# A transformer block on eight cores: later query projection, residuals added by DMA, and a planned order of VectorE's work

## The diff under test

- The second pass's queries are projected after its keys and values, instead of chunk by chunk with them, so xs is loaded twice; its softmax bounds come in two halves (fin P1 and P1 + 1). A projection of keys or queries is spread over two or three blocks in turn, and fillers begin at block 6 instead of 16.
- SyncE issues the first three query loads before the eight stores of xt; the four weight casts are issued one at a time, from the projections of the first pass.
- Squares (for the norm bounds and for relu) go from GpSimd to VectorE.
- Residuals: x is added to the normed tile in SBUF by an accumulating DMA, the sum is stored to out, and the FFN's part is added to out in HBM by a second one. GpSimd adds nothing, and the residual loads and x1_h are gone; T_sb has four buffers instead of two.
- ScalarE's tanh reads the r groups from PSUM, half a tile at a time, and so empties the bank itself; VectorE's copy of them is gone. The temporary of the mix is bf16, in two buffers.
- VectorE's further work is cut into pieces and laid into blocks by plan_pieces with an assumed cost, X, Y and Z first.

```diff
-FB = 16
+FB = 6
...
-    for ch in range(NCH):
-        for r in range(2 * P2):
-            seq.append(("kq", P1 + r % P2, ch, int(r >= P2), m))
-            if pend is not None:
+    for is_q in (0, 1):
+        for ch in range(NCH):
+            for r in range(P2):
+                seq.append(("kq", P1 + r, ch, is_q, m))
+                if pend is not None:
+                    seq.append(("nrm", pend))
+                    pend = None
+                if m % 4 == 3:
+                    pend = m // 4
+                m += 1
+            if not is_q:
+                for it in range(4):
+                    seq.append(("va", ch, it))
+                    seq.append(("vb", ch, it))
+            elif ch % 4 == 3:
                 seq.append(("nrm", pend))
+                seq.append(("fin", P1 + ch // 4))
                 pend = None
-            if m % 4 == 3:
-                pend = m // 4
-            m += 1
-        for it in range(4):
-            seq.append(("va", ch, it))
-            seq.append(("vb", ch, it))
-    seq.append(("nrm", pend))
-    seq.append(("fin", P1))
...
-        if kind in ("kq", "va"):
-            parts = (4, 4)
-        elif kind == "vb":
+        if kind == "vb":
...
-    _who = "a" if _x[1] is None and _x[3] in ("o", "r", "k") else "d"
+    _who = "a" if _x[3] == "r" or (_x[1] is None and _x[3] in ("o", "k")) else "d"
...
-        TH_AT.setdefault(2 * _x[2] + 5, []).append(_x[4:6])
+    if _x[3] == "r" and _x[1] is not None:
+        TH_AT.setdefault(2 * _x[2] + 2, []).append(_x)
...
+PRECAST = {34: "wo", 40: "wr", 46: "wk", 52: "wv"}
...
+COST = {"sq": 0.45, "ksq": 0.45, "os": 1.1, "vs": 1.1, "B": 0.9, "C": 0.8, "C2": 1.4, "D": 0.9,
+        "X": 1.05, "Y": 1.05, "Z": 0.3, "E": 0.9}
+
+
+def pieces(grp):
+    kind = grp[3]
+    if kind == "kq":
+        return [("sq", grp[7], grp[0])]
+    out = []
+    if kind == "k":
+        out.append(("ksq", grp[4], grp[5]))
+    for what in followups(grp):
+        out.append(what)
+        if what[0] == "C":
+            out.append(("C2",) + what[1:])
+    return out
+
+
+def plan_pieces():
+    plan, mixes, queue = [], [], []
+    for b in range(NB + 8):
+        step = (b - 9) % 8 if b >= 9 else 7
+        room = 1.95 - (0.75, 1.1, 1.05, 1.05, 0.55, 0, 0, 0)[step]
+        now = []
+        for grp in ENDS.get(b, ()):
+            if grp[0] is not None and EV_OF[grp[0]][0] == "d":
+                room -= 0.75
+            for what in pieces(grp):
+                if what[0] in ("sq", "ksq"):
+                    now.append(what)
+                    room -= COST[what[0]]
+                elif what[0] in ("X", "Y", "Z"):
+                    mixes.append(what)
+                else:
+                    queue.append(what)
+        for todo in (mixes, queue):
+            while todo and room >= 0.6 * COST[todo[0][0]]:
+                room -= COST[todo[0][0]]
+                now.append(todo.pop(0))
+        plan.append(now)
+    plan[-1] += mixes + queue
+    return plan
+
+
+PLAN = plan_pieces()
...
-    T_sb = [at("T0_sb", D, F32, 172288), at("T1_sb", D, F32, 40960)]
+    T_sb = [at(f"T{i}_sb", D, F32, o) for i, o in enumerate((172288, 40960, 45056, 192512 + 7168))]
...
-    tmp_sb = at("tmp_sb", 512, F32, o6 + 16384)
+    tmp_sb = at("tmp_sb", 1024, BF16, o6 + 16384)
...
     def wait_t_free(e, n):
-        if n >= 2:
-            kind, c, t = T_KIND[n - 2]
+        if n >= 4:
+            kind, c, t = T_KIND[n - 4]
             if kind == "o":
-                e.wait_ge(s_x1, 4 * c + t + 1)
-            elif kind == "v":
-                e.wait_ge(s_res, 4 * c + t + 1)
+                e.wait_ge(s_xn, 4 * c + t + 1)
+                e.wait_ge(d_x1w[n % 4], 16 * T_COUNT[n - 4])
             else:
-                e.wait_ge(s_th, TH_OF[(c, t)])
+                e.wait_ge(d_out[n % 4], 16 * T_COUNT[n - 4])
...
         for n in range(3):
             q_load(n)
+        for ch in range(NCH):
+            e.wait_ge(s_tev, CT * (ch + 1))
+            e.dma_start(out=xt_hbm[ch * 128:(ch + 1) * 128, :],
+                        in_=xall_sb[:, ch * CT * 512:(ch + 1) * CT * 512]).then_inc(d_xt, 16)
...
-        def tanh_tile(c, t):
-            n = T_OF[("r", c, t)]
-            wait_emptied(e, G_OF[("r", c, t, 1)])
+        def gate(g, c, t, ec):
             if c >= 1:
-                e.wait_ge(s_fmm, G_OF[("v", c - 1, t, 1)] + 1)
-                wait_emptied(e, G_OF[("v", c - 1, t, 1)])
-            e.activation(rt_sb[:, t * D:(t + 1) * D], T_sb[n % 2][:], AF.Tanh,
-                         scale=0.5).then_inc(s_th, 1)
+                wait_emptied(e, G_OF[("v", c - 1, t, ec)])
+            e.wait_ge(s_fmm, g + 1)
+            e.activation(rt_sb[:, t * D + ec * 512:t * D + ec * 512 + 512], bank(g), AF.Tanh,
+                         scale=0.5).then_inc(s_fea, 1)
 
         for u in range(NU):
-            for c, t in TH_AT.get(u, ()):
-                tanh_tile(c, t)
+            for g, _, _, _, c, t, ec in TH_AT.get(u, ()):
+                gate(g, c, t, ec)
...
+            tmp = tmp_sb[:, (k % 2) * 512:(k % 2 + 1) * 512]
             e.drain()
-            e.tensor_scalar_mul(tmp_sb[:], xp, mu[1][:, k:k + 1])
+            e.tensor_scalar_mul(tmp, xp, mu[1][:, k:k + 1])
             e.drain()
-            e.scalar_tensor_tensor(dst[:, k * 512:(k + 1) * 512], x, mu[0][:, k:k + 1], tmp_sb[:],
+            e.scalar_tensor_tensor(dst[:, k * 512:(k + 1) * 512], x, mu[0][:, k:k + 1], tmp,
                                    ALU.mult, ALU.add).then_inc(signal, 1)
...
+            if stage == "sq":
+                m, g = c, k
+                p, ch, is_q = KIND_OF[g][1:4]
+                src = qst_at(q_index(p, ch)) if is_q else k_at(p, ch * 512, 512)
+                if m >= 2 * NCH + 4:
+                    e.wait_ge(s_fmm, G_OF[("nrm", m // 4 - 1)] + 1)
+                else:
+                    e.wait_ge(s_pn, m // 4)
+                wait_emptied(e, g)
+                e.tensor_tensor(sq_sb[:, (m % 4) * 512:(m % 4 + 1) * 512], src, src,
+                                ALU.mult).then_inc(s_sq, 1)
+            elif stage == "ksq":
+                f = k
+                i = 8 * c + f
+                k1 = k1r_sb[:, (i % 2) * 512:(i % 2 + 1) * 512]
+                if c >= 1:
+                    e.wait_ge(s_fmm, G_OF[("v", c - 1, 3, 1)] + 1)
+                wait_emptied(e, G_OF[("k", c, f)])
+                e.tensor_tensor(kact_sb[:, f * 512:(f + 1) * 512], k1, k1, ALU.mult).then_inc(s_ksq, 1)
...
-            elif stage == "C":
-                x1 = x3_sb[X3_OF[("o", c, k)] % 2]
+                normed(T_sb[n % 4][:], T_sb[n % 4][:], i, 0).then_inc(s_n3, 1)
+            elif stage in ("C", "C2"):
+                n = T_OF[("o", c, k)]
+                x1 = T_sb[n % 4]
                 d = ln[i % 2]
+                half = 0 if stage == "C" else 1
                 e.drain()
-                e.wait_ge(s_x1, i + 1)
-                for half in range(2):
-                    e.bn_stats(d["st"][:, 6 * half:6 * half + 6], x1[:, 512 * half:512 * half + 512])
-                e.drain()
-                e.bn_aggr(d["mv"][1], d["st"])
-                e.drain()
-                e.tensor_scalar_add(d["ve"][1], d["mv"][1][:, 1:2], EPS).then_inc(s_a4, 1)
+                e.wait_ge(d_acc[n % 4], 16 * T_COUNT[n])
+                e.bn_stats(d["st"][:, 6 * half:6 * half + 6], x1[:, 512 * half:512 * half + 512])
+                if half:
+                    e.drain()
+                    e.bn_aggr(d["mv"][1], d["st"])
+                    e.drain()
+                    e.tensor_scalar_add(d["ve"][1], d["mv"][1][:, 1:2], EPS).then_inc(s_a4, 1)
...
-            for grp in ENDS.get(b, ()):
-                for what in followups(grp)[:1]:
-                    behind(*what)
-            for grp in ENDS.get(b - 1, ()):
-                for what in followups(grp)[1:]:
-                    behind(*what)
+            for what in PLAN[b]:
+                behind(*what)
...
-        for n in ("wo", "wr", "wk", "wv"):
-            e.dma_start(out=wf_hbm[n], in_=wf_h[n]).then_inc(d_wb, 16)
-
-        def x3_load(n):
...
-                n = X3_OF[("o", c, k)]
-                e.wait_ge(d_x3[n % 2], n_dma(n, 2))
+                n = T_OF[("o", c, k)]
                 e.wait_ge(s_n3, i + 1)
-                e.tensor_tensor(x3_sb[n % 2][:], T_sb[T_OF[("o", c, k)] % 2][:], x3_sb[n % 2][:],
-                                ALU.add).then_inc(s_x1, 1)
-                e.wait_ge(s_x1, i + 1)
-                e.dma_start(out=x1_hbm[i * 128:(i + 1) * 128, :], in_=x3_sb[n % 2][:]
-                            ).then_inc(d_x1w[i % 2], 16)
+                e.dma_start(out=T_sb[n % 4][:], in_=x_h[i * 128:(i + 1) * 128, :], accum_op=ALU.add
+                            ).then_inc(d_acc[n % 4], 16)
             elif stage == "C":
+                n = T_OF[("o", c, k)]
                 e.wait_ge(s_a4, i + 1)
```

(133 more changed lines are left out.)

95 lines of the change are left out of this document (27 added, 68 removed).

## What the kernel has to compute

```python
# x: (8, 4096, 1024) float32, 16 heads of 64
def attn(x):                       # on _layernorm(x); then its own layernorm with gamma, beta
    q, k, v = heads(x @ Wq), heads(x @ Wk), heads(x @ Wv)
    scores = einsum('bhqd,bhkd->bhqk', q * scale, k * scale)     # scale = 1/sqrt(sqrt(64))
    return merge(einsum('bhqk,bhkd->bhqd', softmax(scores), v)) @ Wo
def ffn(x):                        # on _layernorm(x)
    x_prev = shift_by_one_token(x)
    xr = mu_r * x + (1 - mu_r) * x_prev
    xk = mu_k * x + (1 - mu_k) * x_prev
    r = sigmoid(xr @ W_r.T)
    return r * (square(relu(xk @ W_k.T)) @ W_v.T)
x = x + _layernorm(attn(_layernorm(x)))
x = x + _layernorm(ffn(_layernorm(x)))
```

## Baseline

| | before |
|---|---|
| median of 3 runs, us | 2667.83 (lowest 2666.21) |
| the profiled execution's own time, us | 2666.83 |
| its span on the slowest core (core 1), us | 2665.3 |
| spans of the eight cores, us | 2640.4 to 2665.3 |
| busy: PE, ACT, DVE, POOL | 2264.8 (85%), 2231.4 (84%), 1376.1 (52%), 564.2 (21%) |
| exp on ScalarE (L646): count, busy, idle before it for PE | 2048, 2108.7, 203.1 |
| residual adds on POOL (L1193, L1213): count, mean | 32 + 32, 2555 and 2536 ns |
| squares on POOL (L1132, L1246): count, mean | 128 + 64, 1055 to 1066 ns |
| load of w2b (second-pass weights): issued at, landing after | 128.2 to 129.3 us, 17.0 to 35.2 us |
| casts of wo, wr, wk, wv to HBM: issued at, landing after | 129.9 to 131.4 us, 53.9 to 111.7 us |
| 1200 to 2480 us: PE fillers (L1051) waiting for DVE T_sb (L796, L799) | 45.7 + 29.1 us |
| DMA x_sb<-x from POOL's queue, median to landing | 6.5 us |

### One profiled run, no edit

One profiled execution on the slowest core, in us unless ns is written; L12 is line 12 of the kernel. 1 busy time (PEld: TensorE's weight loads), 2 busy tenths in 40 slices (PEclk: granted clock), 3 DMA queues, 4 the chain that ended last, 5 costly groups with the idle time before them and its releaser, 6 DMA issues.

```text
span 2665.3 us, 113573 instructions; the slowest of 8 cores (2640.4 to 2665.3 us)
## 1 busy us (share of the span) xinstructions
PE 2264.8 (85%) x47368; PEld 1293.1 (49%) x47368; DVE 1376.1 (52%) x2239; ACT 2231.4 (84%) x2287; POOL 564.2 (21%) x600
## 2 busy tenths in 40 slices
PE   5847999999999987777898898898998988988535
PEld 3424555565555654444455454455454554554313
DVE  6402444444444432226546757657567577568343
ACT  5656999999999999998998898898898988988201
POOL 1201221112111100003013223123133132032333
PEclk9968999999999999999999999999999999999868
DMA  7896011101111020004015225325325234152342
GB/s 191 228 142 95 25 37 37 37 20 38 37 37 34 18 80 26 10 26 129 15 66 165 98 80 161 112 71 160 121 90 154 85 122 145 62 163 103 130 159 95
DMA packets 108174, 240.10 MB, mean 90 GB/s; under 512 B 43168, under 2 KB 75936, under 8 KB 100768
## 3 DMA queue, kind: packets, MB, share of 16 engines
q1 hardware_dynamic: 82304, 134.24, 16.8%
q0 software_dynamic: 25376, 98.60, 13.3%
HBM read 171.98 MB, written 75.50 MB: 93 GB/s over the span
## 4 chain that ended last, share of the span: by engine, by line
PE 60%; DVE 10%; issue 7%; DVEq 7%; ACT 7%; DMA 6%; POOL 3%; ACTq 0%; POOLq 0%; SPq 0%
PE ps L1051 21%; PE ps L1075 15%; PE ps L1092 15%; ACT exp_sb L646 6%; PE ps L1098 6%; DMA x_sb<-x 3%; DVEq L818 2%; DVE tmp_sb L819 2%; DMA q_sb<-qt_h 1%; DVE xr_sb L821 1%; POOL x_sb L1193 1%; DVEq L802 1%; DVE st_sb L804 1%; PE ps L934 1%; DVEq L884 1%
## 5 line engine op out<-in xcount | busy, mean ns | idle before, releaser
L646 ACT ACTIVATE exp_sb<-ps,bias_cols 128x1024 bf16<-128x1024 f32 x2048 | 2108.7, 1230 | 217.3 <-PE ps L1075 203.1
L1092 PE MATMUL ps<-exp_sb,v_sb 128*32 128x256 bf16 x16384 | 762.0, 278 | 44.5 <-issue 30.1
L1075 PE MATMUL ps<-q_sb,k_sb 64*128 64x256 bf16 x8192 | 668.6, 275 | 113.6 <-ACT exp_sb L646 80.7
L1098 PE MATMUL ps<-exp_sb,onesw 128*32 128x256 bf16 x8192 | 589.5, 276 | 4.8 <-issue 4.8
L1075 PEld LDWEIGHTS ps<-q_sb,k_sb 64*128 64x128 bf16 x8192 | 307.7, 95 | 582.9 <-issue 553.7
L1092 PEld LDWEIGHTS ps<-exp_sb,v_sb 128*32 128x32 bf16 x16384 | 348.2, 96 | 272.5 <-issue 265.1
L876 DVE COPY os_sb<-ps 128x512 f32<-128x512 f32 x128 | 88.3, 690 | 401.6 <-PE ps L1098 401.4
L886 DVE RECIPROCAL rec_sb<-rec_sb 128x128 f32<-128x128 f32 x256 | 244.0, 953 | 22.1 <-issue 0.9
L1098 PEld LDWEIGHTS ps<-exp_sb,onesw 128*32 128x32 bf16 x8192 | 224.0, 98 | 13.7 <-issue 6.4
L1051 PE MATMUL ps<-wf_sb,xr_sb 128*32 128x512 bf16 x2048 | 145.0, 403 | 69.3 <-DVE xr_sb L821 39.1
L1051 PE MATMUL ps<-wf_sb,kact_sb 128*32 128x512 bf16 x2048 | 137.2, 391 | 59.3 <-POOL kact_sb L1246 34.3
(11 more groups left out here) (98 smaller groups left out, 1874.4 us busy)
## 6 DMA issues: line engine op xcount, KB each, us to landing
x_sb<-x SPq DMA_DIRECT2D x32, 512.0 KB, 4.7
wf_sb<-wo_b SPq DMA_DIRECT2D x8, 2048.0 KB, 9.6
wf_sb<-wr_b SPq DMA_DIRECT2D x8, 2048.0 KB, 9.4
x_sb<-x POOLq DMA_DIRECT2D x32, 512.0 KB, 6.5
x_h<-x_sb POOLq DMA_DIRECT2D x32, 512.0 KB, 3.9
wf_sb<-wk_b SPq DMA_DIRECT2D x8, 2048.0 KB, 9.9
wf_sb<-wv_b SPq DMA_DIRECT2D x8, 2048.0 KB, 9.8
x_sb<-x_h POOLq DMA_DIRECT2D x32, 512.0 KB, 4.4
```

Source lines behind the costliest of these rows:

```text
L646: e.activation(exp_sb[:, (u % EB) * 1024:(u % EB + 1) * 1024], ps[:, (u % SC) * 1024:(u % SC + 1) * 1024], AF.Exp, bias=bias_cols[:, pair: ...
L1075: mm = e.matmul(ps[:, o + h * 512 + kt * 256:o + h * 512 + kt * 256 + 256], k_at(p, (2 * (u % 16) + kt) * 128, 128)[64 * h:64 * h + 64, :] ...
L1092: e.matmul(ps[32 * j:32 * j + 32, 6 * 512:6 * 512 + 256], v_at(p, 2 * (u % 16) + kt, j), exp_sb[:, eo:eo + 256], start=(u % 16 == 0 and kt ...
L1098: mm = e.matmul(ps[32 * j:32 * j + 32, 6 * 512 + 256:7 * 512], onesw[:], exp_sb[:, eo:eo + 256], start=False, stop=(u % 16 == 15), tile_po ...
```

## Expected

Attention, limited by ScalarE and TensorE together, the start before it and the late groups behind it were taken to set the span: 2668 - 40 (start) - 52 (middle) - 22 (tail) = 2554 us, range 2490 to 2630.

## On the chip

New time over old: 0.9838, so faster.

The changed kernel took 2623.82 us (median) against 2667.97 us before: a ratio of 0.9838, 95% interval 0.9812 to 0.9865, or 44 us. (One of the four executions of each kernel fell in a slower state, 6 to 7% longer; ratios compare the others.) The forecast was 2554 us. Its profiled execution took 2623.9 us, with a span of 2622.4 us on the slowest core (core 2; the eight cores 2594.5 to 2622.4).

A forecast was written before the change was run, and what follows sets the result against it.

The forecast's parts named there:

- The long stretch: Middle of attention, 1,300 operations from 1200 us on: fewer fillers waiting for VectorE, 52 us gained; the whole difference would be 110.
- 2.5 us for GpSimd's add, 6.5 for a load of that size: Middle: VectorE now waits for an accumulating DMA, where GpSimd's add took 2.5 us; a load that size took 6.5.
- The rival of the forecast: VectorE stands about 5 us for each of 32 accumulations, adding 160 us, about 2715 us; slower had chance 0.04.
- The pieces: Middle: pieces, no GpSimd adds and no copy of r remove part of the fillers' wait for VectorE, within the 52 us.
- Start: Stretch before and early in attention: 25 us from the query load, 20 from the casts, 5 taken back, sum 40 us.
- The 25 us for the earlier query load: Start: issued earlier, the query load no longer holds the first scores at 154 us; they wait for the norm bound, 25 us.
- The stand for the second-pass weights: Start: fillers from block 6 stand until w2b lands (145 to 163 us), 5 us taken back.
- the weight casts: Start: the casts leave this stretch, and TensorE's gaps in their time, to about 243 us, go with them, 20 us.
- Behind the last exponential: Tail: residual load, wait for out and eight adds of 2.4 us go, accumulating DMAs take some back, 22 us gained.

## Afterwards

### Why the prediction was wrong: right way, under half the size

The forecast was 2554 us, 114 us faster; the kernel took 2623.8, 44 us faster. That is inside the range of 2490 to 2630 us, but as a change within 2%, to which the forecast gave 0.11.

The main cause is one wait. VectorE works in order, and its list puts the second layernorm's statistics one to four blocks (of two exponentials, about 2.3 us each) behind the start of the accumulating DMA that makes their input, which takes 6 us. VectorE stood 80.3 us for it during the stretch with the o, r, k and v groups (and some 25 us more behind attention); TensorE stood for the copies out of the bank that come behind in VectorE's list, and ScalarE for TensorE. With these statistics moved one group later, and what hangs on them with them, the complete kernel went from a ratio of 0.9838 to 0.9443, and from 2623.82 to 2516.55 us; with the order kept, the first residual left out and the statistics taken without waiting for the DMA, the ratio was 0.9468. So it was neither the accumulation nor the order of the other pieces.

- **The long stretch, exponential 954 to 2047 of 2,048: 52 us forecast, 0 measured (1285.4 us before, 1287.9 after, on the slowest cores).** The step that failed is that VectorE's wait for the accumulating DMA stood in the forecast as a sentence (2.5 us for GpSimd's add, 6.5 for a load of that size) and not in the sum. VectorE had stood 23.4 us for GpSimd's add there before and stood 80.3 us for the DMA now; the stretch became 91 us shorter when the statistics came later (median of the cores; 103 on core 2). An estimate was at hand: 6.5 us less 2.5, for each of the 28 tiles in that stretch, is 112 us. That it comes near is partly luck, since VectorE stood 21 times and not for every tile, and a clock that rose from 0.97 to 1.00 gave part of the gain.
- **The gain itself was there.** Blocks with r, v and the first k groups won 47 us, and without the stand the whole stretch took 1190.6 us (median), 88 below before, where 52 were forecast. The 52 came from 1,300 operations of ScalarE from 1200 us on at 0.04 us each; the profile before has 1,143 there, which makes 46, and 0.04 was a choice without a row behind it.
- **The rival of the forecast** (VectorE stands 5 us for each of 32 accumulations, 160 us, 2715 us in all) was the mechanism that acted. It was given too little weight and too large a price: VectorE stood 105 us in 25 waits, and the gains beside it left the kernel faster.
- **The pieces were taken as a gain.** VectorE's work was cut into pieces and laid into blocks by an assumed cost of each. That is a gain for the blocks with v groups (2.33 us a block in the old order, 2.19 with it). But the plan counts only VectorE's own time, so where it runs late it brings the piece that starts the DMA to one block before the piece that needs it. With VectorE's work in the old order the changed kernel became somewhat faster, 0.9782 (0.9752 to 0.9812).
- **Start, 40 us forecast, 8 measured (27.5 won up to the first exponential, 19.7 given back by exponential 256).** The 25 us for the earlier query load were right. The stand for the second-pass weights was set at 5 us and measured 24.1: it began at 140 us, 12 us after the first exponential, and lasted to 164, though the projections that stood don't read those weights. With a semaphore for their own weights the ratio became 0.9750. And 20 us were put on the weight casts as if moving them removed their cost: TensorE stood 27 us beside them before and 30.5 us at their new place. With three of the four left out the ratio became 0.9725.
- **Between exponential 256 and 954, nothing forecast, 10 us won.** The changed order spreads those projections over more blocks, and GpSimd does less there (72.5 us before, 11.6 after, from 560 to 960 us; VectorE 170 and 172); which of these did it, no run tells.
- **Behind the last exponential, 22 us forecast, 27.5 measured (20.8 on core 2 in both kernels).** Right in sum: residual loads and adds went, and four accumulations in a row (8.1, 7.5, 6.7 and 6.1 us in the chain) took some back.

With the three costs taken out together (the first residual and its wait left out, the wait for weights that are not read, three casts left out) the kernel took 2475 us, below the forecast. That kernel leaves out work; but the complete one with the statistics later, 2516.55 us, is below it too. So the gains were not set too large in sum; the costs beside them were too small or missing.

### What to carry to other kernels

When an addition moves from an engine to an accumulating DMA, its time turns into a latency, and the reader, in an engine that works in order, must stand in the list at least that far behind the start: move it before trusting the gain, and look in the waits for a DMA as releaser of an engine that others wait for. A plan that lays out one engine's work by its own durations must also carry the minimum distance between a piece that starts a transfer and the piece that needs it. A cost that is moved (a cast, a load) is gone only if the place that it moves to has room; one semaphore for several loads makes every reader wait for the last.

### What the runs showed of the hardware

Without GpSimd's adds and squares some of VectorE's instructions, the same in shape, took far less time. Groups of VectorE from 1250 to 2400 us (count, busy us and mean ns), before:

```profile
L821 DVE SCALAR_TENSOR_TENSOR xr_sb<-xnT_sb,mur_c,tmp_sb 128x512 bf16<-128x512 bf16 x48 | 65.2, 1358 | 3.8
...
L821 DVE SCALAR_TENSOR_TENSOR xk_sb<-xnT_sb,muk_c,tmp_sb 128x512 bf16<-128x512 bf16 x48 | 36.1, 751 | 3.6
...
L879 DVE COPY rec_sb<-os_sb 64x256 f32<-64x256 f32 x62 | 29.9, 482 | 5.9 <-issue 0.4
```

and after:

```profile
L877 DVE SCALAR_TENSOR_TENSOR xr_sb<-xnT_sb,mur_c,tmp_sb 128x512 bf16<-128x512 bf16 x51 | 38.3, 752 | 4.0
...
L956 DVE COPY rec_sb<-os_sb 64x256 f32<-64x256 f32 x61 | 17.7, 290 | 5.6
```

Before the change the mix for r took 1358 ns where that for k took 751, and a copy 482 ns that took 294 where GpSimd stood almost idle (960 to 1200 us). The trace of before shows it instruction by instruction, by the profile's times, from 1250 to 2400 us: the mix for r took 752 ns in the 27 cases with no GpSimd instruction beside it and 2138 on average in the 21 with one; all 48 of the mix for k had none beside them. The copy of the sums (L879) took 290 ns in 32 cases without and 688 on average in 30 with one. The Trainium skill, SBUF — State Buffer, section "SBUF: two separate sides", says that VectorE and GpSimd share a pair of ports as an exclusive lock: whichever starts first, a GpSimd instruction or a VectorE instruction in a two-port mode or with two SBUF inputs (these only against a GpSimd instruction that reads SBUF), has it for its whole length. The trace agrees for these groups; copies out of PSUM (689 ns before, 690 after) did not change, and took 688 ns without and 692 with a GpSimd instruction beside them.

An accumulating DMA of x (128 x 1024 float32) landed 6.1 us after its issue (median), a plain load of the same size by GpSimd's queue before the change 6.5. TensorE's granted clock over the stretch with the o, r, k and v groups was 0.97 with VectorE's stands for that DMA and 1.00 when its statistics came later. TensorE stood for its own code beside large casts by DMA, 3 to 8 us at a time on core 2: on all eight cores, each stand of over 1.5 us for which the profile names no releaser ended 0.7 to 1.6 us after a packet of the queue of instructions.
